# First cross attention: unnormalised probabilities, 32-row score tiles, keys split from PSUM, a context loaded in halves

## The edit

Scores are computed for two units at a time, on 32 rows of the array each, in three terms with the high and low parts in separate tiles. ScalarE copies the high part of the keys out of PSUM and VectorE subtracts it from the same PSUM bank. The probabilities stay unnormalised: the reciprocal sums of four units are spread and transposed by one matmul, and multiply the output. The upper half of the transposed probabilities is copied by VectorE, and there are four buffers. Batch 0's context arrives and is split in halves of 512 keys, the weights of the values later; only three pieces are projected ahead of the loop, the other five in it. Some matmuls on a constant run at the start. The diff is cut; the query projection's result is now scaled and split straight into the operand of the scores by ScalarE and VectorE.

```diff
-PIECES = (0, 1, 4, 2, 5, 3, 6, 7)
+STEPS_A = B * NPAIR // 2
+PIECES = tuple((b, n) for b in range(B) for n in ((0, 1, 4, 2, 3, 5, 6, 7) if b == 0 else range(8)))
+FIRST_PIECES = 3
...
+            load_w_a(0, 1, wkv_in)
             load_w_a(2, 3, wq_in)
-            load_w_a(0, 2, wkv_in)
-            for c in range(KC):
-                sp.dma_start(ctxT[:, 0, 0, c], d["ctxT"][0][:, c]).then_inc(ctx_in[0], 16)
-            sp.dma_start(ctxT[:, 1, 0], d["ctxT"][1]).then_inc(ctx_in[1], 16)
+            for h in range(2):
+                at = slice(h * 512, (h + 1) * 512)
+                sp.dma_start(ctxT[:, 0, 0, :, at], d["ctxT"][0][:, :, at]).then_inc((ctx_in[0], ctx0_in)[h], 16)
+            load_w_a(1, 2, wv_in)
             for e in range(2):
                 sp.dma_start(fside[e * S:(e + 1) * S, :], d["fside"]).then_inc(fside_in, 16)
+            sp.dma_start(ctxT[:, 1, 0], d["ctxT"][1]).then_inc(ctx_in[1], 16)
             sp.dma_start(cst[:, CONST_EARLY:], d["consts"][:, CONST_EARLY:]).then_inc(cst_in, 16)
             load_w_a(3, 4, wa_in)
...
+            def low_quarters(b):
+                pool.wait_ge(ctx_high, b)
+                for c in range(KC):
+                    for h in range(2):
+                        at = slice(h * 512, (h + 1) * 512)
+                        ins = nc.gpsimd.tensor_tensor(ctxT_parts[:, b % 2, 0, c, at], ctxT[:, b % 2, 0, c, at],
+                                                      ctxT_parts[:, b % 2, 1, c, at].bitcast(F32), ALU.subtract)
+                ins.then_inc(ctx_low, 1)
...
-                    for jj in range(2):
-                        for e in range(2):
-                            ins = nc.gpsimd.tensor_scalar(qop[:, g % 2, :, jj, :, e, :], qbase[:, :, :, g % 2, g // 2, :].rearrange("p s y q -> p y s q"),
-                                                          pairsel[:, jj * 2 + e:jj * 2 + e + 1], None, ALU.mult)
-                    ins.then_inc(qop_ready, 1)
...
+            pe.wait_ge(warm_set, 1)
+            warm_up(12)
             pe.wait_ge(early_in, 16)
             norm_transposes(0)
+            warm_up(4)
             pe.wait_ge(xnT_ready, TT)
             pe.wait_ge(wq_in, 16)
             projT(6, wq_a).then_inc(q_psum, 1)
-            pe.wait_ge(w_low, 1)
-            pe.wait_ge(ctx0_high, 2)
-            for n in range(4):
-                kv_piece(0, n, bank(n), (0, 1))
-            pe.wait_ge(ctx0_low, 2)
-            for n in range(6):
-                kv_piece(0, n, bank(n), (2,) if n < 4 else (0, 1, 2)).then_inc(kv0_psum, 1)
...
+            for i in range(FIRST_PIECES):
+                kv_piece(i)
+            def a_scores(s):
+                b, p = divmod(2 * s, NPAIR)
...
                 m, j = divmod(p, 4)
-                if u < 2:
-                    pe.wait_ge(key_copied, 2 * (u + 1))
+                if s:
+                    pe.wait_ge(sc_taken, 2 * s)
                 else:
-                    pe.wait_ge(sc_taken, u - 1)
-                if j == 0:
-                    pe.wait_ge(qop_ready, u // 4 + 1)
-                    pe.wait_ge(key_ready, u // 2 + 2)
-                    if b:
-                        pe.wait_ge(key_second, u // 2 - 2)
-                for part in range(2):
-                    for h in range(2):
-                        last = mm(bank(2 * (u % 2) + h), qop[:, u // 4 % 2, j // 2, j % 2, part],
-                                  keyS[b % 2][:, m, j // 2, h * 512:(h + 1) * 512], part == 0, part == 1)
-                last.then_inc(sc_ready, 1)
+                    pe.wait_ge(q_high, 1)
+                    pe.wait_ge(q_low, 1)
+                pe.wait_ge(key_low, 4 * b + 2 * m + 2)
+                for h in range(2):
+                    for k, (a, c) in enumerate(TERMS):
+                        for d in range(2):
+                            rows = slice(32 * (j + d), 32 * (j + d + 1))
+                            last = mm(bank(2 * d + h), qop[rows, a, m * B + b], keyS[b % 2][rows, c, m, h * 512:(h + 1) * 512],
+                                      k == 0, k == len(TERMS) - 1, tile_position=(32 * (j + d), 0))
+                            if h == 1 and k == len(TERMS) - 1:
+                                last.then_inc(sc_ready, 1)
...
             def a_transposes(u):
-                pe.wait_ge(p_ready, u + 1)
-                if u >= 1:
-                    pe.wait_ge(pT_ready, 2 * u)
+                pe.wait_ge(exp_ready, u + 1)
+                if u:
+                    pe.wait_ge(pT_low, u)
+                    pe.wait_ge(pT_up, u)
...
+                pe.wait_ge(norm_ready, g + 1)
...
+                mm(bank(6)[:, P:2 * P], spread_a[:, 1, P + (g % 2) * P:2 * P + (g % 2) * P], ident, True, True).then_inc(pv_ready, 1)
+            for s in range(STEPS_A + 1):
+                if s < STEPS_A:
+                    a_scores(s)
+                if s:
+                    a_transposes(2 * s - 2)
+                first = FIRST_PIECES + 2 * s
+                if first < len(PIECES):
+                    kv_piece(first)
+                else:
+                    pe.wait_ge(val_taken, 4 * B)
                     keep_clock(2, 7)
-                if 2 <= i < UNITS_A + 2:
-                    a_transposes(i - 2)
-                if i == UNITS_A + 1:
+                if s:
+                    a_transposes(2 * s - 1)
+                if first + 1 < len(PIECES):
+                    kv_piece(first + 1)
+                elif first >= len(PIECES):
+                    keep_clock(2, 7)
...
+            def piece_out(i):
+                b, n = PIECES[i]
+                act.wait_ge(side_ready, i + 1)
+                if n < 4:
+                    if b >= 2:
+                        act.wait_ge(sc_ready, NPAIR * (b - 1))
+                    m, h = n // 2, n % 2
+                    copy(keyS[b % 2][:, 0, m, h * 512:(h + 1) * 512], bank(side_bank(i))).then_inc(key_high, 1)
+                else:
+                    if b >= 2:
+                        act.wait_ge(pv_ready, 2 * (b - 1))
+                    k = (n - 4) * 2
+                    copy(val[:, b % 2, k:k + 2, :].rearrange("p n o -> p (n o)"), bank(side_bank(i))).then_inc(val_taken, 1)
...
+            def a_spread(g):
+                act.wait_ge(pv_ready, g + 1)
+                if g:
+                    act.wait_ge(o_merged, g)
+                for e in range(2):
+                    last = copy(spread_a[:, 0, e * S:(e + 1) * S], bank(6)[:, P + e * S:P + (e + 1) * S], scale=parity[:, e:e + 1])
+                last.then_inc(spread_ready, 1)
+            for s in range(STEPS_A + 1):
+                first = FIRST_PIECES + 2 * s
+                if s:
+                    a_probT(2 * s - 2)
+                if s >= 3 and s % 2 == 1:
+                    a_spread((s - 3) // 2)
+                if s < STEPS_A:
+                    a_exp(2 * s)
+                if first < len(PIECES):
+                    piece_out(first)
+                if s:
+                    a_probT(2 * s - 1)
+                if s < STEPS_A:
+                    a_exp(2 * s + 1)
+                if first + 1 < len(PIECES):
+                    piece_out(first + 1)
+            a_spread(UNITS_A // 4 - 1)
...
-            def split_keys(k):
-                b, m, h = k // 4, k // 2 % 2, k % 2
-                src, at = key_raw[:, k % 2, :], slice(h * 512, (h + 1) * 512)
-                first, second = slice(0, S), slice(S, P)
-                dst = [keyS[b % 2][:, m, y, at] for y in range(2)]
-                nc.vector.tensor_copy(dst[0][first], src[first])
-                nc.vector.tensor_copy(dst[1][second], src[second]).then_inc(key_high, 1)
-                dve.wait_ge(key_high, k + 1)
-                if b == 0:
-                    low_part(dst[1][first], src[second], dst[1][second])
-                low_part(dst[0][second], src[first], dst[0][first]).then_inc(key_ready, 1)
...
+            def key_rest(i):
+                b, n = PIECES[i]
+                m, h = n // 2, n % 2
+                at = slice(h * 512, (h + 1) * 512)
+                dve.wait_ge(key_high, keys_before(i) + 1)
+                low_part(keyS[b % 2][:, 1, m, at], bank(side_bank(i)), keyS[b % 2][:, 0, m, at]).then_inc(key_low, 1)
...
-            def a_norm(u):
-                dve.wait_ge(exp_ready, u + 1)
-                link(nc.vector.reciprocal(rinv[:, u:u + 1], rsum[:, u:u + 1]))
-                nc.vector.tensor_scalar(work[:, u % 3, :], work[:, u % 3, :], rinv[:, u:u + 1], None, ALU.mult).then_inc(p_ready, 1)
+            def a_probT(u):
+                if u >= 4:
+                    dve.wait_ge(pv_ready, u // 4)
+                dve.wait_ge(pT_psum, 2 * u + 2)
+                nc.vector.tensor_copy(probT4[:, u % 4, 4:8, :].rearrange("p n r -> p (n r)"), bank(5)).then_inc(pT_up, 1)
+            def a_norm(g):
+                dve.wait_ge(exp_ready, 4 * g + 4)
+                four = slice(4 * g, 4 * g + 4)
+                link(nc.vector.reciprocal(rinv[:, four], rsum[:, four]))
```

(160 more changed lines are left out.)

169 lines of the change are left out of this document (29 added, 140 removed).

## The program it belongs to

```python
def _L0_xattn_ref(query, key, value, attentionMask, Wq, Wk, Wv, Wo):
    q = _split_heads(query @ Wq.T)
    k = _split_heads(key @ Wk.T)
    v = _split_heads(value @ Wv.T)
    scale = 1.0 / jnp.sqrt(jnp.float32(DH))
    logits = jnp.einsum('bhqd,bhkd->bhqk', q, k) * scale
    logits = logits + attentionMask[None, None, :, :]
    attn = jax.nn.softmax(logits, axis=-1)
    out = jnp.einsum('bhqk,bhkd->bhqd', attn, v)
    out = out.transpose(0, 2, 1, 3).reshape(query.shape[0], query.shape[1], D)
    return out @ Wo.T
x = x + _L0_xattn_ref(_layernorm(x, axis=-1), ctx_1024, ctx_1024, fside_SxS2_0, ...)
```

## The kernel as it stood

| what | value |
|---|---|
| time, median of three | 501.3 us |
| span of the profiled execution | 502.3 us |
| TensorE busy | 430.1 us, 86% |
| VectorE busy | 307.7 us, 61% |
| ScalarE busy | 205.6 us, 41% |
| GpSimd busy | 137.0 us, 27% |
| first and last start of the stage's maximum | 31.0 and 166.7 us |

### Profiler output for the unedited kernel

One profiled execution on the slowest core, in us unless ns is written; L12 is line 12 of the kernel. 1 busy time (PEld: TensorE's weight loads), 2 busy tenths in 40 slices (PEclk: granted clock), 3 DMA queues, 4 the chain that ended last, 5 costly groups with the idle time before them and its releaser, 6 DMA issues. The chain is left out here.

```text
span 502.3 us, 8083 instructions
## 1 busy us (share of the span) xinstructions
PE 430.1 (86%) x3284; PEld 331.7 (66%) x3297; DVE 307.7 (61%) x549; ACT 205.6 (41%) x480; POOL 137.0 (27%) x76
## 2 busy tenths in 40 slices
PE   3968879879888798889979799999998887487997
PEld 2756767767765665455556688898897653356766
DVE  3979969968867338612246855445543239787562
ACT  2354656646667426212125332433342135233470
POOL 1602852842630020200015432233300149122000
PEclk9869989989999999889999899999999999598799
DMA  8420073000000279403195022201000080000000
GB/s 265 124 86 12 1 285 155 1 0 3 3 1 1 85 294 417 179 4 132 48 342 250 0 85 85 84 7 80 1 1 1 1 335 0 1 0 1 2 0 23
DMA packets 5449, 42.61 MB, mean 85 GB/s; under 512 B 737, under 2 KB 1377, under 8 KB 2338
## 3 DMA queue, kind: packets, MB, share of 16 engines
q1 hardware_dynamic: 5410, 42.06, 22.2%
HBM read 41.80 MB, written 0.26 MB: 84 GB/s over the span
## 5 line engine op out<-in xcount | busy, mean ns | idle before, releaser
L1412 DVE CUSTOM_DVE_ANT_0 work<-ps,fside 128x1024 f32<-128x1024 f32 x32 | 39.0, 1220 | 25.5 <-PE ps L472 25.5
L1115 ACT ACTIVATE work<-work,nmax 128x1024 f32<-128x1024 f32 x32 | 36.9, 1152 | 41.5 <-DVE nmax L1412 41.4
L1065 ACT ACTIVATE ctxN<-ps 128x512 f32<-128x512 f32 (+1 forms) x78 | 42.4, 588 | 17.7 <-PE ps L472 13.4
L472 PE MATMUL ps<-keyS,qop 128*128 128x512 f32 x128 | 40.6, 442 | 9.4 <-ACT arena L1065 5.4
L472 PE MATMUL ps<-ctxT_parts,qp_high 128*128 128x512 f32 x128 | 39.2, 410 | 2.7 <-DVE qp_low L1359 2.7
L407 POOL TENSOR_TENSOR ctxT_parts<-wide,ctxT_parts 128x2048 fp32r<-128x2048 f32 x7 | 32.2, 4600 | 33.2 <-DVE ctxT_parts L1364 33.0
L1248 ACT ACTIVATE work<-ps,nmax 128x1024 f32<-128x1024 f32 x16 | 17.9, 1116 | 53.9 <-DVE nmax L1634 53.9
L472 PE MATMUL ps<-natural,probT_high 128*128 128x256 f32 x256 | 37.0, 287 | 2.8 <-DVE probT_low L1359 2.8
L472 PE MATMUL ps<-cst 128*128 128x512 bf16 (+1 forms) x133 | 38.1, 415 | 1.2 <-issue 1.0
L593 PE MATMUL ps<-cst,work 128*128 128x128 f32 x256 | 33.4, 273 | 4.9 <-DVE work L1418 2.5
L435 POOL TENSOR_TENSOR keyS<-key_raw,keyS 64x512 fp32r<-64x512 f32 x12 | 20.4, 1704 | 59.1 <-DVE keyS L1373 58.9
(11 more groups left out here) (217 smaller groups left out, 921.6 us busy)
## 6 DMA issues: line engine op xcount, KB each, us to landing
wide<-in_ctxT SPq DMA_DIRECT2D x7, 1024.0 KB, 4.9
ring<-in_experts SPq DMA_DIRECT2D x3, 2176.0 KB, 9.7
wide<-in_experts SPq DMA_DIRECT2D x3, 2176.0 KB, 17.3
arena<-in_experts SPq DMA_DIRECT2D x2, 2176.0 KB, 10.2
ring<-in_w_f SPq DMA_DIRECT2D x2, 2048.0 KB, 9.8
wide<-in_w_c SPq DMA_DIRECT2D x1, 2048.0 KB, 8.6
ctxN<-in_ctxN SPq DMA_DIRECT2D x2, 1024.0 KB, 6.5
ring<-in_ctxN SPq DMA_DIRECT2D x2, 1024.0 KB, 8.4
```

The costliest lines, as they stand in the source:

```text
L472: return nc.tensor.matmul(out, lhsT, rhs, start=start, stop=stop, **kw)
L1065: return nc.scalar.activation(out, in_, ACT.Copy, **kw)
L1115: nc.scalar.activation(work[:, u % 3, :], work[:, u % 3, :], ACT.Exp, bias=nmax[:, u:u + 1], scale=-1.0, accum_out=rsum[:, u:u + 1]).then_ ...
L1412: nc.vector.tensor_tensor_reduce(out=work[:, u % 3, :], in0=banks(2 * (u % 2), 2), in1=fside[:], scale=-1.0, scalar=BIG, op0=ALU.add, op1= ...
```

## Measured

Change in run time: -4.6%.

The changed kernel takes 477.96 us, the median of four executions (475.63 to 480.56), against 501.19 us before, the median of four (499.24 to 504.56): a ratio of 0.9535 with a 95% interval of 0.9481 to 0.9589, or 23 us less. The profiled execution of before was one of its slower ones (504.56 us) and that of the changed kernel one of its faster ones (476.20 us), so their spans, 502.3 and 474.0 us, lie 28 us apart; about 5 us of what the two traces show is this scatter. Ratios compare with the kernel before measured beside each run, and leave out executions that ran disturbed, longer and at a lower granted clock.

The account below looks back on a forecast made before the run. The prediction took TensorE to bind the first cross attention's loop, with VectorE close behind. A start 13 us earlier and a loop 11 us shorter gave 24 us gained: 478 us, range 468 to 490.

Parts of the forecast that it names:

- The start: Ahead of the first cross attention's loop: half the context and three pieces first put the first maximum at 18 us, 13 us earlier.
- the waits: In the loop: TensorE's waits fall from 22 us to about 13, so the loop takes 130 instead of 141 us.
- the terms of TensorE's work: In the loop: 118.7 us, less 10 for scores, plus 8 for pieces moved in, gives 117 us.
- The scores: In the loop: 1.26 us a unit before; pairs on different rows save about 0.3 us a unit, 10 us in all.
- six slots for eight: Scores of two units: twelve 512-column matmuls, paired side by side on different rows, take six slots where eight matmuls took eight.
- The value matmuls that the forecast called in support: Column-tiled value matmuls in the loop: 324 of 274 ns fit in 10.1 us, taken to support side-by-side score matmuls.
- The pieces: Five pieces move from ahead of the loop into it, adding 8 us of TensorE work.
- each also waits for the other: Steady part before the change: TensorE busy 118.7 of 141 us, VectorE 111.8, so each also waits for the other.
- The other side: 32-row score matmuls run one after another: 20 us more, loop 169 us, kernel near 516 us; 4% chance given to slower.

## Afterwards

### Why the prediction was right

The forecast was 478 us, by a gain of 24; it measured 477.96 and 23.2. In the traces the stage is 27.0 us shorter, in two parts of about equal size, and they are the main cause: its first maximum runs 12.4 us earlier, and in the loop behind it TensorE, which paces the stage, waits 12.5 us less (22.3 to 9.8). Its work there stays about the same (118.7 and 116.6 us), because cheaper scores on tiles of 32 rows, and less time at the lower clock level, pay for the pieces that moved in. That TensorE sets the pace is shown by the changed kernel with its twelve score matmuls reading all 128 rows: 494.3 us, 16.3 more (14.0 by the ratios). The start came out within 1 us of its forecast and the waits better than theirs; the terms of TensorE's work did not come out, and that their sum did is luck. So is part of the match in the total: the traces' 27.0 us are 3 more than forecast, and the execution of before that was profiled was its slowest.

- **The start.** The forecast put the first maximum at 18 us instead of 31, from half the context and three pieces ahead; it runs at 18.6. With all eight pieces ahead it ran at 26.1 us and the kernel took 4.8 us more, so about 3 of these 7.5 us came back in a shorter loop. The forecast had the pieces cost as much in the loop as ahead of it, and so had nearly all come back; but that run also had a stretch at a lower clock, and the two were not separated. Nor was the shorter way of the keys tried apart from the earlier half. The sixteen warm matmuls, which the forecast left out, are worth 1.7 us at the first maximum.
- **The scores.** The forecast counted six slots for eight and a saving of 10 us. The mechanism is right: with both units on the same 32 rows a step's scores took 2.95 us instead of 1.59, and the kernel ended where it was before (ratio 1.000). The size is off: before, four matmuls took 1.00 us from their start to the next group's, not the 1.26 us of busy time that the forecast charged; so two units took 2.0, now twelve matmuls take 1.59, and 0.41 us a step and 6.5 us in all are saved, not 10. Two sets of rows side by side gave 2.84/1.59 = 1.8, not 2: in the trace the two of a pair start within 0.01 us and the pairs 0.23 us apart, but the first gap of the twelve is 0.34 us and the last, to the transposes, 0.32. The order of the twelve made no difference (479.0 us with the three terms of one unit in a row). The value matmuls that the forecast called in support lie side by side on columns, so they made the pairing on rows likely and no more. The Trainium skill's page "TensorE: Matmul & The Clock Gate", in its section "Why this matters for your kernels", says that a lone 32-row matmul lasts as long as one of 128 rows. By that, these runs agree, with 2.95 and 2.84 us for twelve.
- **The pieces.** The forecast moved five into the loop, for 8 us. Before, seven of the first eight stood ahead of the scores and not six, and the last ran just behind the first scores, within the loop as measured here: TensorE did 25 pieces in it before (156 value and 72 key matmuls, 12 and 6 a piece) and 29 after. Four pieces at about 1.5 us are 6 us.
- **Terms not priced.** The matmul that transposes the reciprocals for every four units holds TensorE for about 0.42 us, eight times, 3 us. The matmuls that only keep TensorE busy fell from 17 to 6 in the loop, 2 us. And 14 us of the loop before were at the lower clock level, against 3.4 us after: TensorE was busy 12.6 and 3.2 us of them, and as half of such time is what the level costs, about 5 us less is an estimate. So TensorE's 116.6 us, forecast 117, is no hit of the terms: 3.5 us too much saved on the scores and 3 us for the reciprocals both made the forecast too low, and the pieces, the fillers and the clock, 9 us together, pulled the other way. The rest, 2 to 3 us, is not placed. Whether the clock rose by the change or by chance was not tried; only one execution of each kernel was profiled.
- **The waits.** The forecast let them fall from 22 to 13 us, by the relief of VectorE and a link less. They fell to 9.8. With the normalisation put back on VectorE, 7.5 us came back, so that reason holds. But a mechanism was missing: before, while GpSimd made a subtraction of 2048 columns for 4.63 us, a VectorE subtraction of 0.69 us took 4.96. Cutting only that operation into quarters in the kernel before gave 8.1 us; in its trace the loop has 4.3 us less waits and, with two stretches at the lower clock gone, 3.0 us less busy time. The forecast's "each also waits for the other" saw busy time and not this block. The Trainium skill's page "SBUF — State Buffer", in its section "Who interferes with whom", says that of VectorE and GpSimd whoever issues first gets the shared pair of ports for the whole instruction, and the other blocks instead of sharing. The 4.96 us here, and 1.67 us at most with quarters, agree.
- **The other side.** The danger named was that the 32-row matmuls run in turn, with 516 us. Made to run in turn they cost some 24 us, near 502 us, or 494.3 us with all rows: the kernel would then have been level with before, or still faster, not 15 us slower. The forecast of that case had TensorE busy for 147 us and waiting for 22; with all rows it was busy 131.7 and waited 9.7, from 18.6 to 160 us. It charged the matmuls too high and kept all waits of before.

The effects don't add up to 23.2 us: 16.3 (rows), 7.5 (normalisation), 4.8 (three pieces ahead), 1.8 (warm matmuls) and 8.1 (quarters, measured on the kernel before) sum to 38.5, since twelve matmuls on 128 rows is more than the eight of before (2.84 against 2.0 us a pair), and since each relief is worth less where another engine already has slack; the second reason is argued, not tried. How the 8.1 us divides between the quarters and GpSimd's removed queries and key parts in the changed kernel was not tried.

### What to carry to other kernels

Small contractions pay on TensorE only with a partner on other rows: price them by pairs (1.59 us for twelve here, against 2.95 alone), not by their rows, and the exact order in a group of three terms needn't matter. Before rebuilding a stage, look for a VectorE instruction that lasts several times its usual length, and at what GpSimd runs then; cutting one long GpSimd operation in four was a change of a few lines for 8.1 us. When work moves from ahead of a loop into it, count it on the engine that paces the loop: the early start is then in part a loan (five pieces back in front moved the start by 7.5 us and cost 4.8). And add up the terms of a sum that came out right: here most of those for TensorE's work were off and cancelled. Set the clock of the two loops side by side before giving a difference to the code.

### What the runs showed of the hardware that was not expected

- Two sets of rows ran side by side even where three matmuls on one set came before three on the other: 1.60 us for twelve, against 1.59 when they alternate.
- Twelve 32-row matmuls on one set of rows ran under a lower granted clock than twelve with 128 rows (whole-run means of 0.953 to 0.969 against 0.969 to 0.972), and the kernel took 8 us more, although twelve last about as long at full clock (2.95 and 2.84 us).
- In the run with eight pieces ahead, where TensorE waited 1.9 us at 26 us, the granted clock averaged 0.59 from 24 to 40 us, with TensorE busy 12.7 of these 16; in the changed kernel, 18 to 25 us, it was 0.80.
- A GpSimd subtraction of 4.63 us stretched VectorE's 0.69 to 4.96 us and its 0.42 to 4.64 us.
